# First attention of a fused block in another order: two mask-and-score fills among projections, gate weights ahead of row maxima, a rotation in two pieces

**Profile.** How to read it: one execution, slowest core, us unless ns; L and a number is a source line. 1 busy time by engine, 2 the same in 40 slices (tenths; PEclk the granted TensorE clock), 3 DMA queues, 4 the chain that set the end, 5 groups by cost and what they waited for, 6 DMA issues and landing times.

```text
span 168.6 us, 3688 instructions
## 1 busy us (share of the span) xinstructions
PE 149.0 (88%) x1349; PEld 122.9 (73%) x1349; DVE 113.9 (68%) x313; ACT 78.2 (46%) x158; POOL 59.8 (35%) x51
## 2 busy tenths in 40 slices
PE   7797696897698999999999999998999999799951
PEld 7796594675356989867589986765998865689940
DVE  4889369828699964676899727758994476544373
ACT  0750634944702243887322369760224887323300
POOL 8353652699999600557500013041000500500000
PEclk9999999999999999999999999999999999999995
DMA  5833387232003350503310505010022411000001
GB/s 152 250 116 92 95 265 310 56 88 59 2 0 84 102 191 6 189 3 81 97 48 4 187 6 187 6 31 4 0 92 98 128 68 31 4 0 0 4 0 31
DMA packets 11169, 13.33 MB, mean 79 GB/s; under 512 B 1103, under 2 KB 9231, under 8 KB 11151
## 3 DMA queue, kind: packets, MB, share of 16 engines
q1 hardware_dynamic: 8976, 11.36, 22.0%
q10 hardware_dynamic: 2175, 1.74, 3.3%
HBM read 9.32 MB, written 0.52 MB: 58 GB/s over the span
## 4 chain that ended last, share of the span: by engine, by line
PE 65%; DVE 20%; DMA 5%; ACTq 3%; issue 2%; ACT 2%; SPq 0%; DVEq 0%
PE bank L927 19%; PE bank L963 12%; PE bank L1038 6%; PE bank L1020 5%; DVE nmax L666 4%; PE bank L991 4%; PE bank L988 3%; PE bank L1021 3%; ACTq L298 3%; PE bank L1051 2%; DMA cw_sb<-in_cw 2%; PE bank L890 2%; DMA kst<-parts 2%; PE bank L1023 2%; DVE oT_raw L687 2%
## 5 line engine op out<-in xcount | busy, mean ns | idle before, releaser
L415 POOL TENSOR_TENSOR w_lo<-expert,w_hi 128x1024 fp32r<-128x1024 f32 x8 | 18.8, 2354 | 65.8 <-ACT w_hi L494 65.7
L469 ACT ACTIVATE gact<-bank 128x256 f32<-128x256 f32 x48 | 18.4, 383 | 50.8 <-PE bank L927 49.2
L666 DVE TENSOR_REDUCE nmax<-bank 128x2 f32<-128x512 f32 (+1 forms) x48 | 31.7, 682 | 4.2 <-PE bank L991 4.1
L927 PE MATMUL bank<-x_hi,w_hi 128*128 128x256 f32 x96 | 31.1, 326 | 1.9 <-ACT gact L469 1.1
L484 ACT ACTIVATE probs<-bank 128x384 f32<-128x384 f32 x64 | 27.4, 494 | 9.3 <-PE bank L1023 9.0
L927 PE MATMUL bank<-x_lo,w_hi 128*128 128x256 f32 x96 | 26.6, 283 | 0.8 <-DVE x_lo L709 0.7
L927 PE MATMUL bank<-x_hi,w_lo 128*128 128x256 f32 x96 | 26.6, 279 | 0.0
L927 PEld LDWEIGHTS bank<-x_hi,w_hi 128*128 128x128 f32 x96 | 18.1, 189 | 4.1 <-ACT gact L469 1.7
L657 DVE SCALAR_TENSOR_TENSOR act_<-bank,gate_w,gact 128x256 f32<-128x256 f32 x32 | 15.4, 482 | 8.3 <-ACT gact L469 8.0
L963 PE MATMUL bank<-expert,act_ 128*128 128x128 f32 x128 | 19.4, 274 | 0.0
L988 PE MATMUL bank<-mask_sb,ident_bf 128*128 128x256 bf16 (+1 forms) x48 | 14.9, 311 | 4.9 <-DVE nmax L666 2.0
(11 more groups left out here) (137 smaller groups left out, 247.2 us busy)
## 6 DMA issues: line engine op xcount, KB each, us to landing
expert<-in_experts SPq DMA_DIRECT2D x8, 768.0 KB, 4.4
qst<-parts SPq DMA_DIRECT2D x24, 64.0 KB
kst<-parts SPq DMA_DIRECT2D x18, 64.0 KB
shared_sb<-in_shared SPq DMA_DIRECT2D x1, 768.0 KB, 5.8
xT_sb<-in_xT ACTq DMA_DIRECT2D x1, 384.0 KB, 7.4
kst<-parts ACTq DMA_DIRECT2D x6, 64.0 KB
out<-res SPq DMA_DIRECT2D x3, 128.0 KB, 2.1
cw_sb<-in_cw ACTq DMA_DIRECT2D x1, 256.0 KB, 2.9
```

The lines of the kernel that those rows point to most:

```text
L415: nc.gpsimd.tensor_tensor(w_lo[:, k], w[:, 0:2 * I], w_hi[:, k].bitcast(F32), ALU.subtract)\
L469: nc.scalar.activation(gact[:, u % 2], GATE[:, 0:S], ACT.Gelu_apprx_tanh).then_inc(gelu_ready, 1)
L666: nc.vector.tensor_reduce(nmax[:, t, first:first + heads], fill_bank(b, f)[:].rearrange("p (h k) -> p h k", h=heads), AX.X, ALU.max, negat ...
L927: return pe.matmul(dst[:, 0:S], w[:, k, col:col + 128], x[:], start=start, stop=stop)
```

**Old kernel.**

| what | value |
|---|---|
| median time | 170.34 us |
| profiled execution, its own time | 170.36 us |
| span of its profile | 168.6 us |
| mean granted TensorE clock | 0.989 |
| PE (matmul) busy | 149.0 us, 88% |
| DVE (VectorE) busy | 113.9 us, 68% |
| ACT (ScalarE) busy | 78.2 us, 46% |
| POOL (GpSimd) busy | 59.8 us, 35% |
| chain that ended last | PE 65%, DVE 20%, DMA 5% |

**Task.**

```python
h = einsum('bnt,bot->bno', x, einsum('bg,got->bot', y, weight * mask)) + bias   # y: 8 numbers per batch
Q, K, V = split_heads(h @ Wq), split_heads(h @ Wk), split_heads(h @ Wv)
Q, K = rope(Q), rope(K)
attn = softmax(where(causal, Q @ K.T / sqrt(8), -inf))
x = x + merge_heads(attn @ V) @ Wo
w, sel = top_k(softmax(y), 2); w = w / w.sum()            # the gate weights
m = sum(w[e] * mlp(x, expert[e]) for e in sel) + mlp(x, shared)
...
# mlp: down(gelu(x @ gate) * (x @ up))
x = x + quantized_linear(m, ffn_weight) + ffn_bias
```

**Change tried.** VectorE computes the gate weights before the first row maxima and no longer after the second `normalize`; ScalarE's exponential for them moves ahead of two fills of slots with constants. On TensorE, fills 4 and 5 of batch 0 go between the three groups of matmuls of the second batch's projections, and two of the warming matmuls go. The sine part of the rotation of batch 2 moves behind the next copy of attention output. GpSimd takes the second expert's rest first, waits for `x1_lo`, then splits batch 2, and makes the conditioned weight of batch 3 last.

```diff
@@ gpsimd
                 if b == 0:
+                    expert_lo(0, 1)
+                    pool.wait_ge(x1_lo_ready, 1)
+                    split_ahead(AHEAD)
                     weight_of(3)
-                    expert_lo(0, 1)
-                    split_ahead(AHEAD)
@@ scalar
             hidden(1)
+            act.wait_ge(gap_ready, 1)
+            nc.scalar.activation(gexp[:], gap[:], ACT.Exp).then_inc(gexp_ready, 1)
             fill_slot(qst, 2, 0.0)
             fill_slot(kst, 2, ONES_BF)
             values(1)
-            act.wait_ge(gap_ready, 1)
-            nc.scalar.activation(gexp[:], gap[:], ACT.Exp).then_inc(gexp_ready, 1)
@@ vector
             quantized_weight()
+            expert_weights()
             for g in range(len(groups(0))):
...
                         raw(b, i)
+                        if b == 0 and i == 1:
+                            rotary_sin(AHEAD)
...
                         if b == 0 and i == 0:
                             rotary_cos(AHEAD)
-                            rotary_sin(AHEAD)
-                        if b == 0 and i == 1:
-                            expert_weights()
@@ tensor, projections(b)
                 ins.then_inc(qk_done, 1)
+                if b == 1:
+                    fill(0, 4)
                 if b < AHEAD:
...
                     ins.then_inc(swapped_done, 1)
+                if b == 1:
+                    fill(0, 5)
@@ tensor, start
-            for f in range(FILLS // 2 + 2):
+            fill(0, 0)
+            fill(0, 1)
+            fill(0, 2)
+            keep_warm(1)
+            fill(0, 3)
+            projections(1)
+            for f in (6, 7):
                 fill(0, f)
-                if f == 3:
-                    projections(1)
-                elif f >= 2:
-                    keep_warm(1)
+                keep_warm(1)
```

**Effect.** Change in run time: -0.97%.

The changed kernel took 168.92 us in the median of 4 runs (168.63 to 169.01), the kernel before 170.3 us beside it. The ratio is 0.9903 with a 95% interval of 0.9888 to 0.9917, so 1.4 to 1.9 us are gained. The profiled execution itself took 168.63 us.

The account below looks back on a forecast made before the run. Batch 0's attention was taken as bound by hand-overs, TensorE waiting for VectorE. Gains of 0.15 + 0.15 + 1.49 + 0.65 = 2.44 us, less 0.2 us, gave 170.34 - 2.24 = 168.1 us, range 167.3 to 169.2 us.

Parts of the forecast that it names:

- a wait of TensorE of 1.49 us: Second stretch of batch 0's attention: with the gate products made early in VectorE's idle time, this wait goes, 1.49 us gained.
- The rest of x1: Third stretch: with GpSimd held back, VectorE's subtraction falls from 1.07 to 0.42 us, 0.65 us gained as TensorE waits for it.
- The price of the late weight: GpSimd makes batch 3's conditioned weight some 10 us later, close to where TensorE wants it; 0.2 us taken off.
- The fills among the projections: First stretch: fifth and sixth maxima end about 0.6 us sooner, but an expert's arrival holds ScalarE; 0.15 us kept.
- The split rotation: Second stretch: the 1.39 us sine part no longer precedes a copy TensorE wants, but TensorE waits for it later; some 0.15 us.
- The way to the slower side: Start of batch 0's attention: TensorE's clock halves without two warming matmuls, about 5 us more, 173 us; chance of slower 0.04.

**Why the prediction held in its time, and which of its steps did not.**

The kernel was forecast at 168.1 us within 167.3 to 169.2 us, and took 168.92 us; the ratio to the kernel before is 0.9903 (0.9888 to 0.9917). The forecast gain was 2.24 us. The lead, that is, by how much earlier an instruction starts in the changed kernel's trace, was 1.76 us at 60 us and 1.8 us at the end. The time lay inside the range while three steps of the sum missed, partly against each other.

- **The main cause of the gain** is that a wait of TensorE of 1.49 us is gone. It stood in the middle of batch 0's attention, ahead of the first mask-and-score matmuls ("fill") of batch 1. Before, VectorE made the gate weights just there, with 1.10 us for each of two operations on a few elements. The forecast took 1.49 us for moving them, and that held: the lead grew from 0.54 to 2.20 us between the quantized weight's transpose and the fill, and with the gate weights moved alone the kernel was 1.75 us faster than before, as much as with the whole change. Made early, they let VectorE's first row maximum start 0.84 us later (21.84 against 21.00 us), and this cost nothing further on: VectorE had stood idle for 1.33 us before the fifth, and with the gate weights alone moved it still did so for 0.51 us.
- **Why those operations were slow** the forecast did not ask, and took their price for a property of the place. They wait out GpSimd's instruction: before, the sum ran from 41.25 to 42.35 us while a GpSimd multiplication ran from 40.44 to 42.34 us, and the product ended at 43.70 us, a GpSimd addition at 43.67 us. Moved early they met GpSimd again and took 1.66 and 1.10 us, only that TensorE was not waiting for what came behind them. With GpSimd's order alone changed (the second expert's rest first, batch 3's conditioned weight last) they stayed in their place, met an idle GpSimd, took 0.15 and 0.17 us, and the same wait was gone.
- **The rest of x1**, a subtraction of VectorE for which the first matmuls of the MLP wait, was forecast to fall from 1.07 to 0.42 us and to give 0.65 us. It fell to 0.43 us, and the lead grew by 2.85 - 2.20 = 0.65 us. But it is not all owed to GpSimd's waiting: with GpSimd's order as before in the changed kernel, the subtraction took 0.65 us, so the earlier arrival of VectorE alone did 0.42 us of the 0.64.
- **The price of the late weight is the term that was mis-sized.** The forecast called batch 3's conditioned weight "close to where TensorE wants it" and took off 0.2 us, for a weight that comes some 10 us later. It came 14.4 us later (its end moved from 45.54 to 59.91 us), and it cost 1.09 us (the lead fell from 2.85 to 1.76 us). Both engines start from the rest of x1 at 48.7 us: GpSimd then needs 11.2 us to the end of the weight (48.68 to 59.91 us), and TensorE 10.3 us to the matmul that reads it (51.58 to 61.88 us in the kernel before, where nothing held it there). The difference and 0.2 us from the weight's end to the matmul are the loss: 11.2 - 10.3 + 0.2 = 1.1 us. Both start from one event, so an earlier start gives no slack. With only the weight put ahead again the kernel was 1.0 us faster, at a ratio of 0.9845.
- **The fills among the projections** were forecast at 0.15 us, because "ScalarE is held by the arrival of an expert at 29.19 us". This step failed: they gave 0.59 us in the trace, and with them and the two warming matmuls put back the kernel was 0.68 us slower (0.9943 against 0.9903). The arrival was no fixed time: ScalarE took up the expert at 28.21 us in the changed kernel, and at 28.76 us with the fills put back, and in both it had waited only for its own 0.80 us of issuing a transfer. Nor did the arrival decide: with batch 3's weight put ahead the expert did hold ScalarE until 28.98 us, its seven exponentials ended at 30.39 + 3.06 = 33.45 us, and its copy of the second maxima started only at 33.64 us, behind TensorE's transposes of what VectorE had made. Another transfer, that of the second maxima, does stand on the path. In that same execution it took 2.44 us and not 2.10, and there the fills' lead was gone where it ended; the 0.68 us rest on 4 and 6 executions, and not on one trace.
- **The split rotation** (the sine part of batch 2's rotation behind the next copy of attention output) was forecast at 0.15 us and gave nothing (0.9901 with the rotation in one piece, 0.9903 in two). The forecast had seen that TensorE waits for the sine part before the quantized weight's transpose; that wait of 1.08 us replaced one of 1.09 us for the copy of attention output.
- **The sum by the traces** is 0.59 - 0.05 + 1.66 + 0.65 - 1.09 = 1.76 us, against 0.15 + 0.15 + 1.49 + 0.65 - 0.2 = 2.24 us: above all a loss undersized by 0.89 us and a gain undersized by 0.44 us.
- **The way to the slower side**, TensorE's clock falling from 2.4 to 1.2 GHz without two warming matmuls, did not come: the granted clock is 1.00 of full speed, the level of 2.4 GHz, in every stretch from 15 to 70 us before and after. The 7.6 us of matmuls in 10 us that this rival was priced with are found at 34 to 44 us in the kernel before, which is not the start of that attention but for the most part its second half.

The parts do not add. The gate weights alone bring 1.75 us, GpSimd's order alone 0.95 us, the fills with the warming matmuls 0.68 us, and the whole 1.65 us. The first two are two cures for one wait of 1.49 us; once the gate weights are out of the way, GpSimd's order costs 0.9 us (0.9851 with it put back, 0.9903 with it).

**What to carry to other kernels.**

When a tiny VectorE operation takes a microsecond, look first at what GpSimd runs in the same stretch: the operation may end exactly when a GpSimd instruction ends, and then either of the two can be moved, but the gain comes once. When work moves behind an event, add up both engines' times from that event to where they meet again; if they start from the same event, a lead won earlier does not help. And before a wait is called fixed by a transfer, check in more than one trace that the transfer lands at the same time.

**What the runs showed of the hardware.**

A VectorE operation with both inputs in SBUF was held until a GpSimd instruction that reads SBUF, and that had started before it, had ended. The sum and the product of the gate weights, on four and eight elements per partition, took 0.15 and 0.17 us alone and 1.10 to 1.66 us beside one, and ended within 0.03 us of its end. The rest of x1, on 256 elements, took 0.43 us alone. It ended 0.28, 0.27 and 0.28 us behind the end of a GpSimd instruction in three kernels, and so took 1.07 us (the kernel before), 0.65 us (the changed kernel with GpSimd's old order) or 0.83 us (the gate weights moved alone), the less the later VectorE came to it. In the profile the hold counts as busy time. Operations with one input in PSUM were not held: the copy of attention output from PSUM took 0.42 us beside GpSimd's subtraction of weights (before, at 39.85 us) and 0.42 us beside an idle GpSimd (after, at 41.96 us). A cast from SBUF was held as well: in the changed kernel, beside GpSimd's addition from 58.01 to 58.75 us, it took 0.68 us, where the same cast took 0.17 us before.

```profile
58.11 0.68 DVE L679 CAST nparts<-nmax 128x32 bf16<-128x32 f32 x1
```

This is what the Trainium skill, SBUF — State Buffer, section "Who interferes with whom", states: a VectorE instruction with two SBUF inputs contends with a GpSimd instruction that reads SBUF, copies and casts can too, where they run in a 2-port mode, and the one that comes second is blocked until the other has finished. The traces agree, with 0.15 against 1.10 us for the sum of the gate weights; whether the cast ran in such a mode, they don't show.
